# Packed ring words, one ring tile for both weights of an expert, and four lane buffers in a mixture-of-experts kernel

## The diff under test

Five things are changed. The four ring entries of a step (4 bits each) and the number of the last load that it needs are packed into one word a step, by seven small VectorE operations, so that an engine loads one register a step. w13 and w2 of an expert lie behind one another in one ring tile, [128, 16, 1216], and one operation copies both to a lane; the 32 partitions that w2 doesn't fill are cleared by GpSimd at the start of each experts stage. The lane buffer is four steps deep. TensorE's down matmuls no longer wait for a copy of their own. ScalarE does both far copies of a pair, then silu, then both copies of y. To make room, the routing's `onehot` lies in the ring tile, and `se_up` is loaded at the start of each experts stage instead of once.

```diff
-LANE_DEPTH = 3
+LANE_DEPTH = 4
...
+        words = sb("words", [1, STEPS], I32)
...
-        w13 = sb("w13", [P, RING, DC, 2 * INTER])
-        w2 = sb("w2", [IC, RING, 2, D])
+        W13, W2 = DC * 2 * INTER, 2 * D
+        w = sb("w", [P, RING, W13 + W2])
...
-            sp.dma_start(w13[:, j, :, :], a["w13"][bass.ds(e, 1)].rearrange("a p c n -> p (a c) n")).then_inc(w_loaded[j], 16)
-            sp.dma_start(w2[:, j, :, :], a["w2"][bass.ds(e, 1)].rearrange("a p c n -> p (a c) n")).then_inc(w_loaded[j], 16)
+            sp.dma_start(w[:, j, 0:W13], a["w13"][bass.ds(e, 1)].rearrange("a p c n -> p (a c n)")).then_inc(w_loaded[j], 16)
+            sp.dma_start(w[0:IC, j, W13:W13 + W2], a["w2"][bass.ds(e, 1)].rearrange("a p c n -> p (a c n)")).then_inc(w_loaded[j], 16)
...
-            onehot = sb("onehot", [P, NT * K, E])
+            onehot = w[:, :, :].rearrange("p a n -> p (a n)")[:, 0:NT * K * E].rearrange("p (n e) -> p n e", e=E)
...
                 def _(sp):
+                    sp.dma_start(se_up[:, :, :], a["se_up"]).then_inc(up_loaded, 16)
                     sp.wait_ge(norm.sem("xn_done"), norm.count("xn_done", NT))
...
                 def _(pool):
+                    norm.gpsimd(pool, g)
                     pool.memset(xg[:, :, :], 0.0).then_inc(cleared, 1)
-                    norm.gpsimd(pool, g)
+                    pool.wait_ge(cleared, 1)
+                    pool.memset(w[IC:P, :, W13:W13 + W2], 0.0).then_inc(cleared, 1)
+                    pool.wait_ge(cleared, 2)
...
+                    dve.wait_ge(cleared, 2)
                     own(dve.tensor_tensor(onehot[:, :, :], iota[:, 0:E].unsqueeze(1).broadcast_to([P, NT * K, E]),
...
                                       ALU.add).then_inc(row_ready, 1)
+                    own(dve.tensor_scalar(entries[:, :], row[:, 0:STEPS * LANES], RING - 1, None, ALU.bitwise_and))
+                    dve.tensor_copy(last_run[:, :], row[:, 0:STEPS * LANES].rearrange("a (k l) -> a k l", l=LANES)[:, :, LANES - 1])
+                    own(dve.tensor_copy(packed[:, :, :], entries[:, :].rearrange("a (k l) -> a k l", l=LANES)))
+                    for lane in range(1, LANES):
+                        own(dve.scalar_tensor_tensor(packed[:, :, lane], packed[:, :, lane], float(RING ** lane),
+                                                     packed[:, :, lane - 1], ALU.mult, ALU.add))
+                    dve.scalar_tensor_tensor(words[:, :], last_run[:, :], float(RING ** LANES), packed[:, :, LANES - 1],
+                                             ALU.mult, ALU.add)
...
+            copied = sb("copied", [P, LANE_DEPTH, COPIED, W13 + W2])
...
+            def step_word(eng, k):
+
+                return eng.value_load(words[0:1, k:k + 1], min_val=0, max_val=(E + 1) * RING ** LANES - 1)
+
+            def lane_entry(word, lane):
+
+                return (word >> (RING.bit_length() - 1) * lane) & (RING - 1)
+
+            def wait_landed(eng, word):
+
+                eng.wait_ge(w_ready, word >> (RING.bit_length() - 1) * LANES)
...
-                        pe.wait_ge(near13, before_this + k + 1)
-                        pe.wait_ge(far13, before_this + k + 1)
+                        pe.wait_ge(near, before_this + k + 1)
+                        pe.wait_ge(far, before_this + k + 1)
...
-                        pe.wait_ge(near2, before_this + k + 1)
-                        pe.wait_ge(far2, before_this + k + 1)
...
+                    def copy_far(k):
+
+                        word = step_word(act, k)
+                        wait_landed(act, word)
                         if k >= LANE_DEPTH:
                             act.wait_ge(down_done, k - LANE_DEPTH + 1)
+                        act.activation(copied[:, k % LANE_DEPTH, COPIED - 1, :],
+                                       w[:, bass.ds(lane_entry(word, LANES - 1), 1), :].rearrange("p a n -> p (a n)"),
+                                       ACT.Copy).then_inc(far, 1)
...
-                    far_up(0)
+                    copy_far(0)
                     for p in range(PAIRED + 1):
                         if p >= 1:
                             copy_h(p - 1)
-                        if 2 * p + 1 < STEPS:
-                            far_up(2 * p + 1)
-                        if 2 * p < STEPS:
-                            far_down(2 * p)
-                        if p >= 1:
-                            copy_y(2 * p - 2)
-                        if 2 * p + 2 < STEPS:
-                            far_up(2 * p + 2)
+                        for k in (2 * p + 1, 2 * p + 2):
+                            if k < STEPS:
+                                copy_far(k)
                         if p < PAIRED:
                             silu(p)
-                        if 2 * p + 1 < STEPS:
-                            far_down(2 * p + 1)
-                        if 1 <= 2 * p - 1 < STEPS:
-                            copy_y(2 * p - 1)
+                        for k in (2 * p - 2, 2 * p - 1):
+                            if 0 <= k < STEPS:
+                                copy_y(k)
...
+                    def copy_near(k):
+
+                        word = step_word(dve, k)
+                        wait_landed(dve, word)
                         if k >= LANE_DEPTH:
                             dve.wait_ge(down_done, k - LANE_DEPTH + 1)
+                        for lane in range(1, LANES - 1):
+                            last = dve.tensor_copy(copied[:, k % LANE_DEPTH, lane - 1, :],
+                                                   w[:, bass.ds(lane_entry(word, lane), 1), :].rearrange("p a n -> p (a n)"))
+                        last.then_inc(near, 1)
...
                         if p + 1 < PAIRED:
                             copy_x(p + 1)
-                        if 2 * p + 1 < STEPS:
-                            near_up(2 * p + 1)
-                        near_down(2 * p)
-                        if 2 * p + 2 < STEPS:
-                            near_up(2 * p + 2)
-                        if 2 * p + 1 < STEPS:
-                            near_down(2 * p + 1)
+                        for k in (2 * p + 1, 2 * p + 2):
+                            if k < STEPS:
+                                copy_near(k)
                         gate(p)
```

More of the change, by code:

```diff
@@ L104, in build @@
                 experts(nc, g, a, str(n), n, PHASES[:n].count("experts"), out if n == len(PHASES) - 1 else None)
-SLOT_SEMS = ["x_turned", "xgT_done", "near13", "near2", "far13", "far2", "gu_done", "silu_done", "h_done", "h_turned",
+SLOT_SEMS = ["x_turned", "xgT_done", "near", "far", "gu_done", "silu_done", "h_done", "h_turned",
              "hT_done", "y_done"]
@@ L112 @@
 LIST_DEPTH = 3
-LOADS = ["wkv_a", "rope_k", "wkT", "wq_nopeT", "kv_w", "rope_q", "wq_rope", "wvT", "wo_a", "gate", "se_up", "se_down",
+LOADS = ["wkv_a", "rope_k", "wkT", "wq_nopeT", "kv_w", "rope_q", "wq_rope", "wvT", "wo_a", "gate", "se_down",
          "count", "own_head", "w_rot", "rope_b", "wo_b"]
-LATE = {"gate", "se_up", "se_down", "count", "own_head", "w_rot", "rope_b", "wo_b"}
+LATE = {"gate", "se_down", "count", "own_head", "w_rot", "rope_b", "wo_b"}
 LATENT_ONLY = {"wkv_a", "rope_k", "wkT", "wq_nopeT", "kv_w", "rope_q", "wq_rope", "wvT", "wo_a"}
@@ L1001, in experts @@
             freed = sb("freed", [1, P], I32)
+            entries = sb("entries", [1, STEPS * LANES], I32)
+            packed = sb("packed", [1, STEPS, LANES])
+            last_run = sb("last_run", [1, STEPS])
             placef = sb("placef", [P, NT * K])
@@ L1026, in experts @@
             gu_read = sem("gu_read")
+            up_loaded = sem("up_loaded")
+            se_up = sb("se_up", list(a["se_up"].shape))
             def up_bank(n):
@@ L1074, in shared_up @@
                                 col = (s * SHARED_CHUNKS + ch) * P
-                                last = pe.matmul(bank[up_bank(n) + s][:, :], g["se_up"][:, c, col:col + P],
+                                last = pe.matmul(bank[up_bank(n) + s][:, :], se_up[:, c, col:col + P],
                                                  g["xnT"][:, c, half * 512:(half + 1) * 512],
@@ L1089, in _ @@
                     last.then_inc(logits, 1)
-                    pe.wait_ge(loaded["se_up"], 16 * len(LATE))
+                    pe.wait_ge(up_loaded, 16)
                     pe.wait_ge(loaded["count"], 16 * len(LATE))
@@ L1263, in experts @@
             before_this, pairs_before = run * STEPS, run * PAIRED
-            (x_turned, xgT_done, near13, near2, far13, far2, gu_done, silu_done, h_done, h_turned, hT_done,
+            (x_turned, xgT_done, near, far, gu_done, silu_done, h_done, h_turned, hT_done,
              y_done) = (g["slot_sems"][name] for name in SLOT_SEMS)
             xgT = sb("xgT", [P, 2, 2, DC, P])
-            lane13 = sb("lane13", [P, LANE_DEPTH, COPIED, DC, 2 * INTER])
-            lane2 = sb("lane2", [IC, LANE_DEPTH, COPIED, 2, D])
+            copied = sb("copied", [P, LANE_DEPTH, COPIED, W13 + W2])
```

(32 more changed lines are left out.)

## The computation

```python
E, I, TOP_K = 60, 176, 4
gu = x @ se_gate_up_w.T                                   # shared expert, 704 wide
shared = silu(gu[:, :704]) * gu[:, 704:] @ se_down_w.T
shared = shared * sigmoid(x @ shared_gate_w.T)
weights, sel = top_k(softmax(x @ gate_w.T), TOP_K)
for e in range(E):
    gu_e = x @ w13[e].T                                   # 352 wide
    h = silu(gu_e[:, :I]) * gu_e[:, I:]
    sparse += cw[:, e] * (h @ w2[e].T)                    # 256 wide
y = shared + sparse
```

## Where the time went without the edit

| what | before |
|---|---|
| median of 3 runs | 954.95 us (953.27 to 957.06) |
| the profiled execution's own time | 947.5 us |
| its span | 945.6 us |
| granted TensorE clock, mean | 0.95 of full speed |
| PE busy | 803.5 us (85%) |
| VectorE busy | 557.3 us (59%) |
| ScalarE busy | 420.5 us (44%) |
| GpSimd busy | 393.8 us (42%) |
| read from and written to HBM | 99.47 and 15.47 MB |

### One profiled run, no edit

How to read it: one execution, slowest core, us unless ns; L and a number is a source line. 1 busy time by engine, 2 the same in 40 slices (tenths; PEclk the granted TensorE clock), 3 DMA queues, 4 the chain that set the end, 5 groups by cost and what they waited for, 6 DMA issues and landing times. The chain is left out here.

```text
span 945.6 us, 21898 instructions
## 1 busy us (share of the span) xinstructions
PE 803.5 (85%) x6384; PEld 496.6 (53%) x6384; DVE 557.3 (59%) x1374; ACT 420.5 (44%) x1086; POOL 393.8 (42%) x405
## 2 busy tenths in 40 slices
PE   4889999999699689988993599999699689978992
PEld 4556666666455354434452477777545354434462
DVE  3355455555469157765736576776579167766635
ACT  2354343444222147765740355455222247756740
POOL 1032232322312437765730466466313437756620
PEclk9999999999879889999997899999889899998997
DMA  8400000000004929999304000000106839999205
GB/s 308 197 1 1 1 0 0 0 1 1 26 19 134 272 78 293 311 306 293 94 8 178 0 2 0 1 0 1 40 5 180 229 106 306 306 296 295 70 3 223
DMA packets 49088, 108.30 MB, mean 115 GB/s; under 512 B 9740, under 2 KB 14794, under 8 KB 48480
## 3 DMA queue, kind: packets, MB, share of 16 engines
q1 hardware_dynamic: 39968, 90.31, 31.1%
q0 software_dynamic: 9024, 16.82, 6.3%
HBM read 99.47 MB, written 15.47 MB: 122 GB/s over the span
## 5 line engine op out<-in xcount | busy, mean ns | idle before, releaser
L690 POOL TENSOR_TENSOR prob<-prob,rinv 128x512 f32<-128x512 f32 (+1 forms) x128 | 105.3, 826 | 188.8 <-DVE rinv L834 188.3
L1331 POOL DMA_INDIRECT y_rows<-y,dest x94 | 102.6, 1092 | 104.4 <-ACT y L1504 76.4
L1384 PE MATMUL banks<-w,xgT 128*32 x376 | 132.0, 474 | 9.3 <-DVE lane L1545 6.9
L1545 DVE COPY lane<-w 128x704 f32 x188 | 95.0, 546 | 65.7 <-issue 40.7
L1389 PE MATMUL banks<-lane,xgT 128*32 128x352 f32 x1128 | 133.5, 475 | 0.0
L630 ACT ACTIVATE prob<-S,nmax 128x128 f32<-128x128 f32 (+1 forms) x256 | 104.9, 418 | 52.9 <-DVE nmax L828 52.2
L459 PE MATMUL S<-kT,qT 128*128 (+2 forms) x512 | 119.9, 344 | 6.1 <-ACT qT L609 4.5
L957 POOL DMA_INDIRECT xg<-xn_rows,ids x94 | 105.0, 1117 | 42.0 <-issue 23.5
L1472 ACT ACTIVATE lane<-w 128x704 f32 x94 | 74.2, 791 | 59.3 <-SPq L953 40.1
L1420 PE MATMUL banks<-lane,hTs 96*32 96x256 f32 x1128 | 100.5, 385 | 0.0
L1415 PE MATMUL banks<-w,hTs 96*32 x376 | 98.3, 385 | 0.0
(11 more groups left out here) (183 smaller groups left out, 1430.4 us busy)
## 6 DMA issues: line engine op xcount, KB each, us to landing
w<-w_dram SPq DMA_DIRECT2D x120, 352.0 KB
w<-w_dram SPq DMA_DIRECT2D x120, 192.0 KB
w<-y_rows SPq DMA_DIRECT2D x16, 512.0 KB, 7.4
w_wq_nopeT<-wq_nopeT_dram SPq DMA_DIRECT2D x1, 2048.0 KB, 9.1
w_wo_a<-wo_a_dram SPq DMA_DIRECT2D x1, 2048.0 KB, 15.6
xn_rows<-xn SPq DMA_DIRECT2D x2, 1024.0 KB, 4.4
w_se_up<-se_up_dram SPq DMA_DIRECT2D x1, 1536.0 KB, 19.1
xg<-xn_rows,ids POOLq DMA_INDIRECT x94
```

The source lines that it names most:

```text
L690: pool.tensor_tensor(prob[:, p % 4, :, 0:w], prob[:, p % 4, :, 0:w], rinv[:, i, 2 * p:2 * p + 2].unsqueeze(2).broadcast_to([P, 2, w]), ALU ...
L1331: pool.indirect_dma_start(g["y_dram"], bass.IndirectOffsetOnAxis(ap=dest[:, k:k + 1].bitcast(U32), axis=0), y[:, k % YD, :], None, bounds_ ...
L1384: pe.matmul(G[p % 2][0:SLOT, s, 0:2 * INTER], xgT[:, p % 2, s, c, 0:SLOT], w13[:, bass.ds(at[k], 1), c, :].rearrange("p a n -> p (a n)"), ...
L1545: last = dve.tensor_copy(lane13[:, k % LANE_DEPTH, n, :, :], w13[:, bass.ds(e, 1), :, :].rearrange("p a c n -> p (a c) n"))
```

## Forecast, written ahead of the run

The prediction took TensorE and the DMA engines to share the limit in the two expert runs; -4 us from merged copies and +1.5 us from packing gave -2.5 us, so 952.5 us, range 941 to 966.

## On the chip

Slower: a run takes 1.4% more time than it did.

The changed kernel took 964.34 us (median of 4, 962.05 to 966.51) against 954.11 us (median of 4, 951.99 to 957.06) for the kernel before on the same chip: 10.2 us slower by the medians, whose quotient is 1.011. The ratio on record is 1.014 (95% interval 1.0101 to 1.0178), which would be 13 us; nothing shows why the two differ, so the loss is taken as 10 to 13 us. The profiled executions lie 16.5 us apart (spans 962.1 and 945.6 us), since that of the kernel before, 947.5 us, is 6.6 us under its median and that of the changed kernel, 963.98 us, is at its median.

The account below looks back on a forecast made before the run.

Parts of the forecast that it names:

- The failed step: Start of each experts stage: GpSimd's clearing of the ring's lower rows, about 7 us, should hide behind VectorE's wait for logits.
- Packing: Before the lists: some seven small VectorE operations, 1.4 us a run, partly hidden behind TensorE; +1.5 us for both runs.
- Steps: Two expert runs of 47 steps: merged copies save 0.16 us (VectorE) and 0.15 us (ScalarE) a step; credited -4 us.
- the slopes: Lane copies: 0.66 and 0.91 ns an element between two sizes, giving 883 ns (VectorE) and 1257 ns (ScalarE) for 1216 elements.
- DMA does not fill: Stretches of the expert runs not filled by transfers, from which the copies' saving was credited at 2 us a run.
- The named way to slower: Steps: gate_up also waits for w2's copy, 0.7 us later; half the 94 steps, a third each, lists exposed: 968 us.
- Second load of se_up: Start of each experts stage: loading se_up again should be hidden, adding no time.

## Looking back

### Why the prediction was wrong

The prediction was 952.5 us, 2.5 us faster, with a range to 966 us; the kernel took 964.34 us, 10.2 us slower than the kernel before. The time lies inside the range, on the other side of the kernel before.

**The failed step.** The prediction said that the clearing of the ring's lower rows takes about 7 us and "runs while VectorE waits for the logits and should be hidden". The size was right: 6.95 us. Its place was not. After the reciprocal root of the layer norm GpSimd clears xg, the tile for gathered rows, and then the ring's rows, while VectorE starts writing xn, the normalized x; xn takes 2.67 us in the kernel before, and only then comes the wait for logits. One xn operation that takes 0.41 us elsewhere took 7.09 us beside the clearing, 0.14 us more than the clearing itself, and everything up to the steps came 6.7 us later for it. **This is the main cause of the measured time:** the clearing put alone into the kernel before made that 14.4 us slower (965.95 against 951.52 us), and making both clearings wait for xn in the changed kernel brought its ratio to the kernel before from 1.014 down to 1.0029 (954.17 against 951.52 us).

The prediction had no term for a second step of the same kind: the change also moves the old clearing of xg, 1.38 us, from ahead of the root to behind it. It holds the first xn operation of each stage up by 1.0 us (1.43 against 0.41 us) and no longer holds up the variance operation ahead of the root (0.17 instead of 0.69 us), so the move costs about 0.5 us a stage.

The profile before could have told: the clearing of 1.38 us (251.53 to 252.91 us) stood beside that variance operation, which began at 252.24 us and took 0.69 us, while the same operation takes as little as 0.17 us elsewhere in that profile. Later in the same stage a GpSimd multiply stands beside a VectorE comparison:

```profile
304.08 1.27 POOL L1052 TENSOR_TENSOR shT<-sg,up 128x512 f32<-128x512 f32 x1 [4.46 <-ACT up L1142]
304.17 1.72 DVE L1242 TENSOR_TENSOR in_row<-w_count,partf 128x512 f32<-128x512 f32 x1
```

The comparison takes 1.72 us there; the median of its sixteen is 0.69 us.

The Trainium skill, on its page "SBUF — State Buffer", section "SBUF: two separate sides", calls the port pair that VectorE and GpSimd share an "exclusive lock, not a bandwidth split": of a GpSimd operation and a VectorE operation in a two-port mode, whichever starts first holds it for the whole instruction and the other waits, and `tensor_scalar`, the kind that writes xn, is among those that can enter such a mode. By that rule, the trace agrees: the xn operation that starts 0.01 us behind the clearing lasts the clearing's 6.95 us plus 0.14 us and the ones after it are back at 0.4 us.

**Packing.** The prediction gave seven small operations 1.4 us a stage, half hidden, +1.5 us in all. They took about 2.6 us in the first stage (300.18 to 302.83 us), 1.25 us of it one operation beside a GpSimd multiply that takes 0.23 us alone. With the clearings out of the way, moving them behind the lists brought the median from 954.17 to 951.99 us, so they cost about 2.2 us, with ranges that overlap. The term was right in kind and, as far as that shows, a little small.

**Steps.** The prediction gave the merged copies -4 us. They cost less engine time, as it said: 820 and 1217 ns for one copy, against the slopes' 883 and 1257. But with clearings and packing both out of the way the changed kernel stands at 0.9996 (0.997 to 1.0022) of the kernel before, so the gain is 0 within 3 us, and the earlier root's 0.5 us a stage are in it. Transfers fill the middle of the steps (1.05 share at 295 GB/s) in both kernels, as predicted, and halving the later loads takes some 12 us a stage off both, to 926.28 us for the kernel before and 924.64 us for the changed one without the two costs (the full kernel before took 951.12 us there). The part wrongly credited is the one that "DMA does not fill". The first eight pairs of steps, from one copy of x to the ninth, take 48.6 and 48.0 us in the kernel before and 49.2 and 49.6 us in the changed one, no less. Why is argued, not shown: with the loads halved TensorE is busy 94% of a 40 us stretch of the steps in both kernels, and of the 18.9 us for which VectorE is idle before its copies 10.1 us are waits for TensorE's down matmuls.

**The named way to slower** was gate_up waiting for a longer copy. Such waits are there (9.1 us against 5.4 in the first stage's trace, 9.0 against 5.1 with the loads halved), but the steps took 158.2 and 158.3 us against 157.3 and 158.0, so no loss clear of the scatter came of it. That the time named for it, 968 us, came near the measured one is luck: the loss has another cause.

**Second load of se_up.** It is issued at 251.2 us and lands 6.8 us later, well before its first use at 273.7 us: hidden as predicted.

**What stays open.** The parts in the two profiles (xn 15.4 us, less 1.0 for the variance operation, packing 3.4, steps 1.2) come to about 19 us, and the runs show a loss of 10 to 13 us. Single executions of one kernel lie up to 11 us apart here (948.89 to 959.95 us over ten runs), so the traces price each part but not their sum.

### What to carry to other kernels

Before an added GpSimd operation is called hidden, put its start and end beside VectorE's row, operation by operation: an idle VectorE for ten microseconds is of use only if the operation starts after the work in front of the gap. One wait that holds GpSimd back until that work is done can give back the operation's whole length: here xn went from 10.38 to 2.67 us. And engine time saved by merging copies shortens a loop only where that engine sets its pace; look at what ends the idle time of the busiest engine first.

### What the runs showed of the hardware

A GpSimd clearing of only 32 partitions held up a VectorE operation on all 128, for its whole length (6.95 and 7.09 us). Another VectorE form beside a clearing went at its usual speed: the eight variance aggregations beside the 1.38 us clearing of the kernel before took 0.64 us, as they did in the changed kernel with GpSimd idle. So in these two cases what the clearing cost depended on the VectorE operation beside it.

The stretch from xn to the logits holds the same TensorE work in both stages, yet took 13.0 us in the first and 10.4 in the second in the profile of the kernel before. By windows:

```profile
core 0: us, PE busy (x) PEld busy (x) DVE busy (x) ACT busy (x) POOL busy (x), PEclk, DMA share, GB/s
254.70:267.70 13.00, 11.45 (x49) 10.60 (x50) 2.87 (x10) 2.96 (x5) 0.00 (x0) 0.50 0.25 82
679.20:689.60 10.40, 8.82 (x49) 7.99 (x50) 2.88 (x9) 2.96 (x5) 0.00 (x0) 0.66 0.31 102
```

The granted clock was 0.50 (1.2 GHz throughout) and 0.66 (part of it at 2.4 GHz). With the clearing behind xn it was 0.50 and 13.0 us in both stages. In the changed kernel the second stage's stretch is 17.4 us, of which xn's hold-up is 7.7, so the rest takes 9.7 us, and the granted clock is 0.63 over it:

```profile
687.80:705.20 17.40, 8.16 (x50) 7.33 (x51) 10.55 (x10) 2.97 (x5) 8.20 (x2) 0.63 0.33 123
```

So putting the clearings behind xn gave 7.7 us back in that stage and 3.3 us went to the lower clock, in these two executions; the stretches from xn to the logits fell by 12.1 us over both stages and not by 15.4.
